# First weights through ScalarE's queue, warm-ups with changing columns, and a reordered end on VectorE

**Profile.** The page is one execution under the profiler, slowest core; times in us unless marked ns, Lnnn a source line. Parts: engine busy times, 40 slices in busy tenths (PEclk is TensorE's granted clock), DMA queues, the critical chain, the costliest instruction groups (busy, mean ns, idle before and its releaser), DMA issues.

```text
span 144.8 us, 1922 instructions; the slowest of 8 cores (143.6 to 144.8 us)
## 1 busy us (share of the span) xinstructions
PE 137.8 (95%) x596; PEld 110.7 (76%) x596; DVE 117.2 (81%) x101; ACT 85.5 (59%) x96; POOL 25.4 (18%) x40
## 2 busy tenths in 40 slices
PE   6999999999999999999999999999999999999930
PEld 2378888888888888888888888888888888888820
DVE  0355754699899799799899879878899999999983
ACT  3535639999999999997969759755712210000000
POOL 7000050004206016022040020020022012242000
PEclk9999999999999999999999999999999999999997
DMA  4999809993998997999447326326029679999822
GB/s 62 234 243 339 288 23 281 240 324 44 158 208 216 187 215 186 183 224 212 106 132 140 146 16 130 146 16 137 2 10 156 128 68 96 146 149 158 186 113 109
DMA packets 6778, 22.29 MB, mean 154 GB/s; under 512 B 1008, under 2 KB 1008, under 8 KB 6000
## 3 DMA queue, kind: packets, MB, share of 16 engines
q0 software_dynamic: 3024, 13.69, 54.0%
q1 hardware_dynamic: 3744, 8.48, 17.8%
HBM read 14.77 MB, written 7.40 MB: 153 GB/s over the span
## 4 chain that ended last, share of the span: by engine, by line
PE 90%; DVE 5%; issue 2%; DVEq 1%
PE logits L694 25%; PE logits L695 25%; PE logits L693 25%; PE logits L664 9%; PE logits L659 5%; DVE retain L546 3%; DVE retain L530 2%; DVEq L56 0%; DVE retain L573 0%; DVE retain L555 0%; DVEq L507 0%; DVEq L528 0%; DVEq L570 0%; DVEq L571 0%; DVEq L553 0%
## 5 line engine op out<-in xcount | busy, mean ns | idle before, releaser
L693 PE MATMUL logits<-x_high,wg_high 128*128 128x512 f32 x108 | 42.0, 389 | 0.0
L694 PE MATMUL logits<-x_low,wg_high 128*128 128x512 f32 x108 | 42.0, 389 | 0.0
L695 PE MATMUL logits<-x_high,wg_low 128*128 128x512 f32 x108 | 42.0, 389 | 0.0
L693 PE MATMUL logits<-x_high,wc_high 128*128 128x512 f32 x64 | 24.9, 389 | 0.0
L694 PE MATMUL logits<-x_low,wc_high 128*128 128x512 f32 x64 | 24.9, 389 | 0.0
L695 PE MATMUL logits<-x_high,wc_low 128*128 128x512 f32 x64 | 24.9, 389 | 0.0
L693 PEld LDWEIGHTS logits<-x_high,wg_high 128*128 128x128 f32 x108 | 20.3, 188 | 4.2
L694 PEld LDWEIGHTS logits<-x_low,wg_high 128*128 128x128 f32 x108 | 20.3, 188 | 4.2
L695 PEld LDWEIGHTS logits<-x_high,wg_low 128*128 128x128 f32 x108 | 20.3, 188 | 4.1
L484 DVE TENSOR_TENSOR_SCAN state<-retain,start_at 128x1032 f32<-128x1032 f32 x8 | 18.5, 2307 | 3.3 <-ACT retain L371 3.3
L494 DVE TENSOR_TENSOR_SCAN total<-retain,ones_at 128x516 f32<-128x516 f32 x16 | 19.3, 1214 | 0.0
(11 more groups left out here) (52 smaller groups left out, 164.2 us busy)
## 6 DMA issues: line engine op xcount, KB each, us to landing
state<-x_rows_dram POOLq DMA_DIRECT2D x8, 516.0 KB, 6.1
out_dram<-state SPq DMA_DIRECT2D x6, 516.0 KB, 4.9
weight<-w_gates_dram SPq DMA_DIRECT2D x8, 256.0 KB, 8.2
x_high<-x_dram POOLq DMA_DIRECT2D x2, 1024.0 KB, 9.1
x_low<-x_dram POOLq DMA_DIRECT2D x2, 1024.0 KB, 9.9
out_dram<-state POOLq DMA_DIRECT2D x3, 516.0 KB, 6.1
x_tile<-x_rows_dram SPq DMA_DIRECT2D x4, 258.0 KB, 6.9
state<-x_rows_dram SPq DMA_DIRECT2D x2, 516.0 KB, 8.5
```

The costliest lines, as they stand in the source:

```text
L693: nc.tensor.matmul(bank[:, :], high, xh, start=c == 0, stop=False)
L694: nc.tensor.matmul(bank[:, :], high, xl, start=False, stop=False)
L695: done = nc.tensor.matmul(bank[:, :], low, xh, start=False, stop=c == KC - 1)
```

**Timings so far.**

- time, median of 3: 146.9 us (146.64 to 147.43)
- the profiled execution: 146.41 us, span 144.8 us
- spans of the 8 cores: 143.6 to 144.8 us
- TensorE matmul busy: 137.8 us (95%)
- VectorE busy: 117.2 us (81%)
- ScalarE busy: 85.5 us (59%)
- chain that ended last: PE 90%, DVE 5%, issue 2%

**Reference program.**

```python
f = sigmoid(x @ W_f.T + b_f)
i = sigmoid(x @ W_i.T + b_i)
s = f + i + 1e-8
candidate = x @ W_h.T + b_h
log_cum = cumsum(log(f / s + 1e-8), axis=1)
padded = concatenate([0, log_cum], axis=1)
scaling = exp(log_cum[:, -1:, :] - padded[:, :-1, :])
hidden = cumsum(scaling * (i / s) * candidate, axis=1)
out = x + hidden + exp(log_cum) * initial_hidden[:, None, :]
```

**Modification.** The first half of W's first slice (the forget and input weights of unit 0) is loaded by ScalarE's queue, and is split by itself; the other half follows on SyncE's queue. VectorE casts the first slice of `x` in place of ScalarE. TensorE begins with the two tiles of unit 0. The warm-ups multiply a tile `ripple` of alternating 1.3 and -0.7, which VectorE fills first, in two portions of 10 and 2. At the end, `gate(0)` goes ahead of `decay_base(last)` on VectorE, ScalarE's first two candidate biases go ahead of `retained(last)`, and each `finish_whole` goes behind the next unit's product. The core of the diff:

```diff
-WARM_UPS = 14
-CAST_WARM_UPS = 3
+WARM_UPS = 10
+CAST_WARM_UPS = 2
+        FIRST_W, REST_W = slice(0, 2 * P), slice(2 * P, 4 * P)
...
             for c in range(KC):
                 sp.dma_start(x_tile[:, c, :], x_rows[0, :, c, :]).then_inc(first_x_loaded[c], 16)
-                load_w(c)
                 if c == 0:
+                    sp.dma_start(raw[0][:, REST_W], w_source(0)[:, REST_W]).then_inc(w_loaded[0], 16)
                     load_w(KC)
+                else:
+                    load_w(c)
...
+            def first_weights_high():
+                act.wait_ge(first_w_loaded, 16)
+                nc.scalar.copy(W_TILES[0][0][:, FIRST_W], raw[0][:, FIRST_W]).then_inc(first_w_high, 1)
...
+            act.dma_start(raw[0][:, FIRST_W], w_source(0)[:, FIRST_W]).then_inc(first_w_loaded, 16)
             load_sigmoid()
+            first_weights_high()
             for c in range(KC):
-                split_high(c)
+                if c >= 1:
+                    split_high(c)
                 weights_high(c)
...
                 recip(k + 1)
+            for j in range(2):
+                bias_candidate(0, j)
             retained(last)
-            for k in range(MOVED):
+            for k in range(1, MOVED):
...
+            def first_high():
+                dve.wait_ge(first_x_loaded[0], 16)
+                nc.vector.tensor_copy(
+                    steps(x_high[:, 0, 0, :]), behind_pads(x_tile[:, 0, :])
+                ).then_inc(first_x_high, 1)
...
+            def first_weights_low():
+                high, low, rows = W_TILES[0]
+                dve.wait_ge(first_w_high, 1)
+                nc.vector.tensor_tensor(
+                    low[:, FIRST_W], rows[:, FIRST_W], high.bitcast(F32)[:, FIRST_W], ALU.subtract
+                ).then_inc(first_w_low, 1)
...
+            nc.vector.memset(ripple[:, :], 1.3).then_inc(ripple_ready, 1)
+            dve.wait_ge(ripple_ready, 1)
+            nc.vector.memset(ripple[:, ::2], -0.7).then_inc(ripple_ready, 1)
+            first_high()
             for c in range(KC):
                 first_low(c)
+                if c == 0:
+                    first_weights_low()
                 weights_low(c)
...
+            gate(0)
             decay_base(last)
-            gate(0)
             sum_info(0)
...
                 gate_candidate(u)
+                if u > 2 * WHOLE:
+                    finish_whole(u - 1)
                 sum_unit(u)
-                if u >= 2 * WHOLE:
-                    finish_whole(u)
...
+            finish_whole(UNITS - 2)
             gate_candidate(UNITS - 1)
...
-                ones = nc.const_aps.tensor(1.0, [P, TOK], BF16)
                 for _ in range(count):
-                    nc.tensor.matmul(logit_bank[BANKS - 1][:, :], ones[:, 0:P], ones, start=True, stop=True)
+                    nc.tensor.matmul(
+                        logit_bank[BANKS - 1][:, :], ripple[:, 0:P], ripple[:, :], start=True, stop=True
+                    )
...
+                unit, rest, later = order[0:2], order[2:4], order[4:8]
+                pe.wait_ge(first_x_high, 1)
+                pe.wait_ge(first_w_high, 1)
+                first_part(unit, 0, low_w=False, low_x=False)
+                pe.wait_ge(x_low_ready, 1)
+                first_part(unit, 0, low_w=False, low_x=True)
+                pe.wait_ge(first_w_low, 1)
+                first_part(unit, 0, low_w=True, low_x=False)
+                for tiles, split in ((rest, w_split(0)), (later, w_split(KC))):
+                    pe.wait_ge(w_high_ready, split)
+                    first_part(tiles, 0, low_w=False, low_x=False)
+                    first_part(tiles, 0, low_w=False, low_x=True)
+                    pe.wait_ge(w_low_ready, split)
+                    first_part(tiles, 0, low_w=True, low_x=False)
...
+            pe.wait_ge(ripple_ready, 2)
             warm_up(WARM_UPS)
             pe.wait_ge(first_x_loaded[0], 16)
             warm_up(CAST_WARM_UPS)
-            pe.wait_ge(w_loaded[0], 16)
-            warm_up(CAST_WARM_UPS)
             first_gates()
```

More of the change, by code:

```diff
@@ L83, in build @@
         keep = sb("keep", [P, 2, ROW])
+        ripple = sb("ripple", [P, TOK], BF16)
         eps = sb("eps", [P, 1])
@@ L98, in build @@
         w_loaded = [sem(f"w_loaded{n}") for n in range(W_CHUNKS)]
+        first_w_loaded = sem("first_w_loaded")
+        first_w_high = sem("first_w_high")
+        first_w_low = sem("first_w_low")
         bias_loaded = sem("bias_loaded")
@@ L106, in build @@
         consts_ready = sem("consts_ready")
+        ripple_ready = sem("ripple_ready")
         start_ready = sem("start_ready")
+        first_x_high = sem("first_x_high")
         x_high_ready = sem("x_high_ready")
@@ L345, in weights_high @@
                 act.wait_ge(w_loaded[n], 16)
-                nc.scalar.copy(high, rows).then_inc(w_high_ready, 1)
+                cols = REST_W if n == 0 else slice(0, 4 * P)
+                nc.scalar.copy(high[:, cols], rows[:, cols]).then_inc(w_high_ready, 1)
             def gates(k, j):
@@ L428, in _ @@
         def _(dve):
+            def first_high():
[3 more added lines that the diff above has]
+                ).then_inc(first_x_high, 1)
             def first_low(c):
-                dve.wait_ge(x_high_ready, c + 1)
+                if c == 0:
+                    dve.wait_ge(first_x_high, 1)
+                else:
+                    dve.wait_ge(x_high_ready, c)
                 nc.vector.tensor_tensor(
@@ L437, in second_high @@
                 dve.wait_ge(second_x_loaded[1], 16)
-                dve.wait_ge(x_high_ready, KC + 1)
+                dve.wait_ge(x_high_ready, KC)
                 nc.vector.tensor_copy(
@@ L444, in second_low @@
             def second_low(i):
-                dve.wait_ge(x_high_ready, KC + 1 + i)
+                dve.wait_ge(x_high_ready, KC + i)
                 nc.vector.tensor_tensor(
@@ L453, in weights_low @@
                 dve.wait_ge(w_high_ready, w_split(n))
-                nc.vector.tensor_tensor(low, rows, high.bitcast(F32), ALU.subtract).then_inc(w_low_ready, 1)
+                cols = REST_W if n == 0 else slice(0, 4 * P)
+                nc.vector.tensor_tensor(
+                    low[:, cols], rows[:, cols], high.bitcast(F32)[:, cols], ALU.subtract
+                ).then_inc(w_low_ready, 1)
+            def first_weights_low():
+                high, low, rows = W_TILES[0]
+                dve.wait_ge(first_w_high, 1)
+                nc.vector.tensor_tensor(
+                    low[:, FIRST_W], rows[:, FIRST_W], high.bitcast(F32)[:, FIRST_W], ALU.subtract
+                ).then_inc(first_w_low, 1)
             def sum_gates(k):
@@ L671, in first_gates @@
             def first_gates():
[L673 to L685, removed]
+                unit, rest, later = order[0:2], order[2:4], order[4:8]
[12 more added lines that the diff above has]
+                    first_part(tiles, 0, low_w=True, low_x=False)
+                for c in range(1, KC):
+                    pe.wait_ge(x_high_ready, c)
+                    pe.wait_ge(w_high_ready, w_split(c))
+                    first_part(order[0:4], c, low_w=False, low_x=False)
+                    pe.wait_ge(x_low_ready, c + 1)
+                    first_part(order[0:4], c, low_w=False, low_x=True)
+                    pe.wait_ge(w_low_ready, w_split(c))
+                    first_part(order[0:4], c, low_w=True, low_x=False)
             def project(u, kind, begin=0):
```

**Effect.** The kernel needs nearly the same time, 0.39% less.

The changed kernel takes 146.25 us (median of 19 runs), the kernel before 146.82 us beside it: ratio 0.9961, 95% interval 0.9944 to 0.9979, about 0.57 us faster.

A forecast was written before the change was run, and what follows sets the result against it. The prediction took TensorE to bound the kernel, with 90% of the chain that ended last. It summed 0.8 us at the start and 0.2 us at the end to 1.0 us gained, forecasting 145.9 us, range 145.0 to 146.8.

The forecast's parts named there:

- Warm-ups, not data, held the first matmul: Start of the kernel before: 20 warm-ups run to 8.34 us, though x's cast begins at 5.17 us.
- The start's gain: Start of TensorE's real work: begins near 7.05 us with 12 warm-ups, effective start 7.2 us, 0.8 us gained.
- The fills: Two VectorE fills ahead of the warm-ups: estimated at 0.8 us together, so the warm-ups start near 1.9 us.
- the loss to the low clock: First real matmuls on TensorE: some 0.17 us lost to half speed if the clock rises at 7.4 us.
- The rise: TensorE's clock at the start: pitch goes from 0.43 to near 0.22 us about 5.5 us after the first warm-up.
- the changing columns: Warm-ups on TensorE: if their changing columns lift the clock sooner, the time is nearer 145.2 us; no separate chance given.
- The own queue for W's first unit: Load of W's first unit at the start: only makes the operands ready before they are asked for.
- The end: VectorE's last product: four operations, about 3.3 us, behind the one before it; starts 0.2 us earlier relative to TensorE.
- The sum: Whole kernel: 0.8 us from the start plus 0.2 us at the end, 1.0 us gained, 145.9 us.
- The way to the other side: Start: clock rises only near 10 us, 0.5 us lost, about 147.3 us; slower by over 0.5% had chance 0.09.

**Why the prediction was right, and where it was off.**

**The cause.** The gain comes from starting real work after 12 warm-ups instead of 20. The kernel before with only that edit had the ratio 0.9957 (0.9932 to 0.9982), the start of the change alone 0.9958 (0.9943 to 0.9973), the whole change 0.9961 (0.9944 to 0.9979), and the new order at the end alone 0.9989 (0.9969 to 1.0009), which is not told apart from nothing. The changed kernel with 20 warm-ups was not run: that its other parts bring nothing clear is read from these equal ratios. On the slowest core, work at full speed starts in effect (the first real matmul's time, had all of them run at 2.4 GHz) at 7.75 us instead of 8.18, and the last product starts at 139.22 us instead of 139.84.

**Warm-ups, not data, held the first matmul: right.** On the slowest core of before the cast of x began at 5.17 us, W's cast behind it ended at 6.41 us, and the first real matmul came at 7.99 us. With 12 warm-ups and nothing else changed it came at 7.20 us on the latest core, after a wait of 0.74 us for W's cast: there the data is the limit.

**The start's gain was mis-sized: 0.8 us forecast, 0.43 us measured.** The forecast had the first real matmul at 7.05 instead of 7.99 us and took off 0.17 us, for real matmuls that run at half speed until the clock rises at 7.4 us. The first real matmul did come at 7.08 us, but by luck, since two errors cancel. The fills hold the warm-ups to 2.36 us and not to 1.9 (1.26 us instead of the estimated 0.8), since VectorE begins only at 1.24 us and the second fill waits 0.22 us for the first. Against that, only eleven pitches of 0.43 us, not twelve, lie between the first warm-up and the first real matmul (2.36 to 7.08 us). The term that failed is the loss to the low clock. The rise was taken from one core as 5.5 us after the first warm-up; that fits the slowest cores, but counted from 2.36 us it comes at about 8 us. So the first real matmul is 0.91 us earlier and the full-speed start only 0.43 us: 0.48 us and not 0.17 us is lost to the low clock. By the pitch of the weight loads, the rise comes 3 to 5.9 us after the first warm-up, by core, over the kernel before, the changing columns and the constant ones. Filling the tile with 1.0 left the ratio at 0.9962 (0.9941 to 0.9983), so the changing columns buy no earlier clock.

**The own queue for W's first unit did not make the operands ready earlier.** That was its forecast use. In the profiles of two kernels that differ in this queue alone (12 warm-ups on the constant ones, no fills), the cast of x begins at 5.30 us in the mean of the cores with the own queue and at 4.80 without, W's first cast at 5.48 and 5.52, and both casts have ended at 5.88 and 5.93: x comes later, W no earlier. The changed kernel hides most of this, since its warm-ups run to 7.08 us on the slower cores. But with the same start and the tile filled with 1.0, x's cast began at 6.92 us on one core, which made it the latest of those read. Where the warm-ups began 1.26 us earlier, without fills, TensorE waited up to 1.17 us for x, and the ratio stayed at 0.9958 (0.9928 to 0.9987).

**The end: the row as forecast, the sum not.** The last product was to hang on four operations behind the product ahead of it, about 3.3 us; they take 3.28 us, and it starts 0.74 us behind the last matmul instead of 0.94, the 0.2 us that were forecast. The forecast's own numbers (136.2 + 3.3 = 139.5 against 139.84 us) give 0.3 us; 0.2 came out because the product ahead starts 0.18 us behind its last matmul (135.94 against 135.76 us). But the two terms do not add: with the new start and the old order the lag is 0.62 us. A wait of 0.40 us on VectorE ahead of the last pair's normalisation is gone there; that this shortens the lag is argued from the rows, not tried. So by the rows the new order gains 0.20 us on the old start and loses 0.12 us on the new one; the times are too close to show either.

**The sum.** 0.8 + 0.2 = 1.0 us was forecast, 0.43 + 0.20 = 0.63 us (139.84 to 139.22 in the rows) is what the slowest core shows up to its last product, and 0.57 us what the times show. That these two agree is in part luck: the changed kernel's profiled execution lost more than 0.63 us again behind that product, and its span was 145.1 us against 144.8. The start's part stands better: in two more profiles with the same two starts, that of the changed end alone and that of the changed start alone, the last matmul of the latest core ends at 139.02 and 138.62 us, 0.40 us apart. The gain of 0.39% lies in the class within 0.5%, which had a chance of 0.29, and not in the favoured one (faster by over 0.5%, chance 0.62). The way to the other side, a clock that rises only near 10 us, was seen on no core.

**What to carry to other kernels.**

Count warm-ups against the arrival of the first operands and look at all cores, not at one profile of one core. A warm-up that runs when the operands are there is pure delay, even at the low clock: a real matmul at a pitch of 0.43 us does work, a warm-up none. How far below 12 this holds was not run. When the warm-ups are cut, the operands come next, so a second queue that slows the first of them must be looked at before it is called free. Test parts of a change together with each other: by the rows here, a reordering that wins on the old schedule loses on the new one.

**What the runs showed of the hardware.**

**The rise of TensorE's clock.** After the first warm-up TensorE runs at 1.2 GHz (pitch 0.43 us) for 3 to 5.9 us, by core, although the stretches of the profile give a granted clock of 1.00 there; the pitch tells it. The Trainium skill (TensorE: Matmul & The Clock Gate, "What's actually happening") says that the point of transition depends on where the first matmul falls against a monitor that does not start with the kernel. That the cores of one run differ agrees with it, but the Trainium skill gives a variation of 500 ns to either side, and here it is 3 to 5.6 us in the profile of the kernel before alone; no run here tests the reason.

**A clock of 0.81 on pairs of cores.** In the kernel with 12 warm-ups on the ones, no fills and all early loads on SyncE's queue, the granted clock of one or two pairs of cores was 0.81 to 0.82 in all six runs; in the profiled one it fell between 10 and 15 us, with TensorE busy without a break, and these cores took 162 to 163 us against 142 to 143 us of the others. The kernel before, in the same series, had it in one run of 17, the changed kernel with constant fills in five of 14, the changed kernel itself, in another series, in none of 19. The Trainium skill (TensorE: Matmul & The Clock Gate, "Seeing it yourself", the note on the peak-current limiter) states 13/16 of the clock for a whole die from its third busy core on. The level agrees (0.81), the rest in most runs does not: two cores of a die were at 0.82 while its other two, just as busy, kept 0.99 or more, and the kernel before runs all eight at 0.99. In that kernel's one run of 17, though, all four cores of a die fell, to 0.82 and 0.86. What sets it off is open.

**The last store takes longer when neighbours end together.** From the end of VectorE's last scan to the end of the span it took 2.4 us on the slowest core of before and 3.4 us in the changed kernel's profile. Over the eight profiles, 11 pairs of cores (0 and 1, 2 and 3, and so on, at full clock) whose last scans ended within 0.21 us of each other have a mean of 3.06 us, the 18 pairs 0.33 us or more apart 2.54 us. In the profiled execution this took back about 1 us, more than the start and the end had gained. It is a correlation of these profiles and was not tried by itself.

**A wait of 0.40 us on VectorE** ahead of the last pair's normalisation stands in the three kernels with the old start (0.39 to 0.42 us on every core) and in none of those with the new; its cause is open.
